# Rebuilding the filling of a diffusion transformer block and reordering its passes

### Which function is being tuned?

```python
mod = jax.nn.swish(c) @ w_mod + b_mod
sh_msa, sc_msa, g_msa, sh_mlp, sc_mlp, g_mlp = jnp.split(mod, 6, axis=1)
xn = _ln(x) * (1 + sc_msa[:, None, :]) + sh_msa[:, None, :]
qkv = xn @ w_qkv + b_qkv
qkv = qkv.reshape(B, N, 3, NH, HD).transpose(2, 0, 3, 1, 4)
q, k, v = (qkv[0], qkv[1], qkv[2])
q = _ln(q, g_q)
k = _ln(k, g_k)
attn = jax.nn.softmax(jnp.einsum('bhqd,bhkd->bhqk', q, k) * HD ** (-0.5), axis=-1)
o = jnp.einsum('bhqk,bhkd->bhqd', attn, v)
o = o.transpose(0, 2, 1, 3).reshape(B, N, H) @ w_proj + b_proj
x = x + g_msa[:, None, :] * o
xn2 = _ln(x) * (1 + sc_mlp[:, None, :]) + sh_mlp[:, None, :]
h = jax.nn.gelu(xn2 @ w1 + b1, approximate=True)
x = x + g_mlp[:, None, :] * (h @ w2 + b2)
```

### Which lines change?

It touches the order of nearly every engine's list.

- Filling: of the first LayerNorm's broadcast rows only those of sequence 0 are made by full products. Those of sequences 1 and 2 are picked out of the finished modulation rows by one product each (`row_product`). The rows of sequence 2 no longer come from DRAM. Modulation rows 2 and 3 are made ahead of the first qkv, rows 4 and 5 after the last. The waits on the split of the qkv weights are finer.
- Stacking: for the first two sequences six of the 18 transfers are issued by GpSimd, as soon as the high parts are there. The stack of sequence 0 is issued ahead of the store of the modulation rows.
- Passes: the second LayerNorm of sequence 0 is transposed in the middle of pass 1. The w1 split moves partly into the filling, the low part of w2 into pass 1. From pass 1 on, the q and k transposes follow the last `values`, the first LayerNorm's transpose comes before the projection, and the second LayerNorm's transpose after the last `up` and `down` of the pass.
- Hidden tiles have three buffers, and each `up` is issued one unit earlier. The second LayerNorm's split input has one buffer where it had two.

The diff, cut to its core (each line is shown with eight columns of indentation less):

```diff
+def xs(which, n):
+    return xs_early if which == 0 and n == 1 else xs_own[which]
+def stacked(n):
+    return 64 * min(n + 1, STACK_SPLIT) + 96 * max(n + 1 - STACK_SPLIT, 0)
+def stacked_high(n):
+    return 32 * min(n + 1, STACK_SPLIT)
+def score_bank(p, u):
+    return 6 if u == 1 and p != 1 else 2 if u % 2 == 0 else 0
...
-            stack_rows(sp, s_stk[k], k, 0, Q_HI, K_HI)
+            if n >= STACK_SPLIT:
+                stack_rows(sp, s_stk[k], k, 0, Q_HI, K_HI)
...
     sp.dma_start(cond[:, :, :], condT.rearrange("(k p) b -> p k b", p=KM)).then_inc(s_cond, 16)
+    load_mod(slice(0, 2 * H), s_mod1)
     load_x(0)
-    load_mod(slice(0, 2 * H), s_mod1)
     load_weights("qkv")
...
     load_weights("w1")
+    stack(0)
+    load_x(3)
     sp.wait_ge(s_rows, 6)
...
     sp.dma_start(mod_scratch[:, :, :], mod_rows[:, :, :]).then_inc(s_stored, 16)
+    sp.dma_start(raw_w2[:, :, :], w2.rearrange("(k p) n -> p k n", p=P)).then_inc(s_w2raw, 16)
     sp.wait_ge(s_stored, 16)
-    load_scale(0, 2)
-    load_x(3)
-    stack(0)
-    sp.dma_start(raw_w2[:, :, :], w2.rearrange("(k p) n -> p k n", p=P)).then_inc(s_w2raw, 16)
     load_scale(0, 3)
+    load_scale(1, 0)
+    load_residual(0)
     load_x(4)
-    load_residual(0)
-    load_scale(1, 0)
     load_gate2(0)
...
+        if p == 0:
+            stack(p + 1)
         if p + 4 < SEQS:
...
             load_x(p + 5)
+        if 0 < p < SEQS - 1:
+            stack(p + 1)
         if p + 1 < SEQS:
-            stack(p + 1)
...
+    def stack_high(n):
+        pool.wait_ge(s_qkh, BLOCKS * n + BLOCKS)
+        for k in range(BLOCKS):
+            pool.wait_ge(s_score, scored_before(n, k))
+            stack_rows(pool, s_stkh[k], k, 0, Q_HI, K_HI)
...
     ln_power(0, 1)
+    stack_high(0)
     ln_power(0, 2)
     for p in range(SEQS):
-        if p + 3 < SEQS:
+        if 0 < p < SEQS - 3:
+            ln_power(0, p + 3)
+        if p + 1 < STACK_SPLIT:
+            stack_high(p + 1)
+        if p == 0:
             ln_power(0, p + 3)
...
+    def row_product(dst, n, kind):
+        return nc.tensor.matmul(dst, ident[0:SEQS, n:n + 1].broadcast_to((SEQS, P)), mod_rows[:, kind, :], start=True, stop=True)
...
-    for n in range(2):
-        for kind in range(2):
-            last = mod_product(psum[:, 4 + 2 * n + kind, 0:H],
-                               lambda k, rows: silu[0:rows, k, n:n + 1].broadcast_to((rows, P)), kind)
-        last.then_inc(s_bcmm, 1)
+    for kind in range(2):
+        last = mod_product(psum[:, 4 + kind, 0:H], lambda k, rows: silu[0:rows, k, 0:1].broadcast_to((rows, P)), kind)
+    last.then_inc(s_bcmm, 1)
     for kind in range(2):
...
     ln_transpose(0, 0)
-    pe.wait_ge(s_w["qkv"], 1)
-    pe.wait_ge(s_scale[0], 32)
+    pe.wait_ge(s_rows, 2)
+    pe.wait_ge(s_scale[0], 16)
+    for kind in range(2):
+        last = row_product(psum[:, 4 + kind, 0:H], 1, kind)
+    last.then_inc(s_bcmm, 1)
+    pe.wait_ge(s_mod2, 32)
+    for kind in range(2, 4):
+        last = mod_rows_product(kind, kind - 2)
+    last.then_inc(s_rowmm, 1)
+    pe.wait_ge(s_w["qkv"], 2)
     for half in range(2):
         qkv(0, 0, half)
-    pe.wait_ge(s_rows, 2)
-    for half in range(2):
-        qkv(0, 1, half)
+    pe.wait_ge(s_rows, 4)
+    qkv(0, 1, 0)
     ln_transpose(0, 1)
-    pe.wait_ge(s_mod2, 32)
-    for kind in range(2, 4):
-        last = mod_rows_product(kind, 2 + kind)
-    last.then_inc(s_rowmm, 1)
+    qkv(0, 1, 1)
+    pe.wait_ge(s_scale[0], 32)
+    for kind in range(2):
+        last = row_product(psum[:, 4 + kind, 0:H], 2, kind)
+    last.then_inc(s_bcmm, 1)
     pe.wait_ge(s_v, 1)
...
         qkv(1, 0, half)
-    pe.wait_ge(s_rows, 4)
-    for kind in range(4, 6):
-        last = mod_rows_product(kind, kind)
-    last.then_inc(s_rowmm, 1)
     qk_transpose(0, 0)
     qk_transpose(0, 1)
-    pe.wait_ge(s_rows, 6)
+    pe.wait_ge(s_scale[0], 48)
     qk_transpose(0, 2)
...
         qkv(1, 1, half)
+    pe.wait_ge(s_v, 3)
+    for kind in range(4, 6):
+        last = mod_rows_product(kind, kind + 1)
+    last.then_inc(s_rowmm, 1)
     pe.wait_ge(s_v, 4)
...
         scores(p, 0)
-        if p >= 1:
+        if older:
             pe.wait_ge(s_xs[1], p)
...
         values(p, 0)
+        if p == 0:
+            pe.wait_ge(s_xs[0], 3)
         if older:
             pe.wait_ge(s_yg, TILES * (p - 1))
-        elif p == 0:
-            pe.wait_ge(s_xs[0], 3)
         scores(p, 3)
+        if p == 1:
+            pe.wait_ge(s_pg, TILES)
+            ln_transpose(1, 0)
         scores(p, 4)
-        if ahead:
+        if p == 1:
+            scores(p, 5)
+            values(p, 1)
+            scores(p, 6)
+            pe.wait_ge(s_xs[1], 1)
             qkv(p + 2, 0, 0)
-        scores(p, 5)
-        if ahead:
             qkv(p + 2, 0, 1)
-        values(p, 1)
-        scores(p, 6)
-        scores(p, 7)
+            scores(p, 7)
+        else:
+            if ahead:
+                qkv(p + 2, 0, 0)
+            scores(p, 5)
+            if ahead:
+                qkv(p + 2, 0, 1)
+            values(p, 1)
+            scores(p, 6)
+            scores(p, 7)
+        if p == 0:
+            values(p, 2)
+            pe.wait_ge(s_exp, UNITS * p + UNITS - 1)
+            qk_transpose(p + 1, 0)
+            qk_transpose(p + 1, 1)
         if ahead:
...
             qkv(p + 2, 1, 0)
-        values(p, 2)
+        if p >= 1:
+            values(p, 2)
         if ahead:
             qkv(p + 2, 1, 1)
-        if more:
+        values(p, 3)
+        if more and p >= 1:
             pe.wait_ge(s_exp, UNITS * p + UNITS - 1)
...
             qk_transpose(p + 1, 1)
-        values(p, 3)
         for t in range(TILES):
...
             up(m, 1)
+        if p + 3 < SEQS:
+            pe.wait_ge(s_qkl, BLOCKS * (p + 1) + BLOCKS)
+            ln_transpose(0, p + 3)
         project(p, 0)
...
         if mlp:
+            up(m, 2)
             down(m, 0)
-            up(m, 2)
+            up(m, 3)
             down(m, 1)
-        if p + 3 < SEQS:
-            pe.wait_ge(s_qkl, BLOCKS * (p + 1) + BLOCKS)
-            ln_transpose(0, p + 3)
-        if mlp:
-            up(m, 3)
+            up(m, 4)
             down(m, 2)
-        pe.wait_ge(s_pg, TILES * p + 2)
-        ln_transpose(1, p)
-        if mlp:
-            up(m, 4)
+            pe.wait_ge(s_pg, TILES * p + 2)
+            ln_transpose(1, p)
     last_m = SEQS - 1
...
     up(last_m, 1)
+    up(last_m, 2)
     pe.wait_ge(s_yg, TILES * last_m)
...
         down(last_m, i)
-        if i + 2 < MU:
-            up(last_m, i + 2)
+        if i + 3 < MU:
+            up(last_m, i + 3)
...
         mod_row(kind, kind)
+    ln_high(0, 0)
+    round_weights("qkv")
+    round_tail("qkv")
     first_scale(1)
-    act.wait_ge(s_centred, 1)
-    round_weights("qkv")
-    ln_high(0, 0)
-    round_tail("qkv")
+    act.wait_ge(s_rowmm, 2)
+    for kind in range(2, 4):
+        mod_row(kind, kind - 2)
     round_weights("proj")
...
     qkv_read(0, 0)
+    ln_high(0, 1)
     qkv_read(0, 1)
-    ln_high(0, 1)
-    act.wait_ge(s_rowmm, 2)
-    for kind in range(2, 4):
-        mod_row(kind, 2 + kind)
+    first_scale(2)
+    round_weights("w1")
     qkv_read(1, 0)
-    act.wait_ge(s_rowmm, 3)
-    for kind in range(4, 6):
-        mod_row(kind, kind)
     for i in range(BLOCKS):
...
     qkv_read(1, 1)
+    act.wait_ge(s_rowmm, 3)
+    for kind in range(4, 6):
+        mod_row(kind, kind + 1)
     ln_high(0, 2)
+    round_tail("w1")
     load_table(ACT.Exp)
-    act.wait_ge(s_stored, 16)
...
         m = p - 1
-        for u in range(6):
-            exp(p, u)
-        if ahead:
+        if p == 1:
+            for u in range(4):
+                exp(p, u)
+            ln_high(1, 0)
+            for u in range(4, 7):
+                exp(p, u)
             qkv_read(p + 2, 0)
-        for u in range(6, UNITS):
-            exp(p, u)
+            exp(p, 7)
+        else:
+            for u in range(6):
+                exp(p, u)
+            if ahead:
+                qkv_read(p + 2, 0)
+            for u in range(6, UNITS):
+                exp(p, u)
         if p == 0:
-            round_weights("w1")
-            round_tail("w1")
+            qk_high(p + 1, 0)
+            qk_high(p + 1, 1)
         if mlp:
...
         if more:
-            for i in range(BLOCKS):
+            for i in range(2 if p == 0 else 0, BLOCKS):
                 qk_high(p + 1, i)
         o_high(p)
+        if mlp:
+            gelu(m, 0)
+            gelu(m, 1)
+        if p + 3 < SEQS:
+            ln_high(0, p + 3)
         if p == 0:
...
         if mlp:
-            gelu(m, 0)
-            gelu(m, 1)
-            gelu(m, 2)
-        if p + 3 < SEQS:
-            ln_high(0, p + 3)
-        if mlp:
-            gelu(m, 3)
-        ln_high(1, p)
-        if mlp:
-            gelu(m, 4)
-        if more:
-            load_table(ACT.Exp)
+            for i in range(2, MU):
+                gelu(m, i)
+            if more:
```

(172 more changed lines are left out.)

44 lines of the change are left out of this document (21 added, 23 removed).

### Where does the old version spend its time?

How to read it: one execution, slowest core, us unless ns; L and a number is a source line. 1 busy time by engine, 2 the same in 40 slices (tenths; PEclk the granted TensorE clock), 3 DMA queues, 4 the chain that set the end, 5 groups by cost and what they waited for, 6 DMA issues and landing times.

```text
span 364.0 us, 6479 instructions
## 1 busy us (share of the span) xinstructions
PE 308.9 (85%) x2404; PEld 254.4 (70%) x2404; DVE 227.8 (63%) x552; ACT 206.5 (57%) x349; POOL 15.9 (4%) x30
## 2 busy tenths in 40 slices
PE   0948953996299999999999999999999889979995
PEld 0617542665166997699769976997699679759995
DVE  3464856049784877587758775877376768336532
ACT  6061541695358448844884488448844973764331
POOL 4000000000000000000000000000000000000000
PEclk9997995698659999999999999999999999999999
DMA  7980015674440446144603551145014514520010
GB/s 186 241 253 1 2 28 173 167 249 126 131 128 2 108 136 157 36 107 129 165 32 78 137 154 34 43 133 163 32 44 137 156 34 131 163 75 2 1 50 32
DMA packets 21194, 37.82 MB, mean 104 GB/s; under 512 B 3024, under 2 KB 13754, under 8 KB 21160
## 3 DMA queue, kind: packets, MB, share of 16 engines
q1 hardware_dynamic: 21160, 37.37, 37.1%
HBM read 19.01 MB, written 2.42 MB: 59 GB/s over the span
## 4 chain that ended last, share of the span: by engine, by line
PE 73%; DVE 9%; ACT 6%; issue 6%; DMA 4%; SPq 2%; DVEq 0%; ACTq 0%
PE psum L372 29%; PE psum L476 16%; PE psum L429 9%; PE psum L417 6%; PE psum L358 5%; PE psum L404 2%; PE psum L440 2%; PE psum L380 2%; DMA raw_mod<-in_b_mod 2%; ACT prob L686 1%; DMA qkT<-qk_parts 1%; SPq L211 1%; DVE qk_parts L899 1%; PE psum L382 1%; DVE o_lo L921 1%
## 5 line engine op out<-in xcount | busy, mean ns | idle before, releaser
L686 ACT ACTIVATE prob<-psum 128x1024 f32<-128x1024 f32 x64 | 62.6, 1020 | 13.2 <-PE psum L417 12.2
L702 ACT ACTIVATE hidden<-psum 128x512 f32<-128x512 f32 (+1 forms) x40 | 21.7, 543 | 46.8 <-PE psum L372 46.8
L476 PE MATMUL psum<-w_hi,hid_hi 128*128 128x288 f32 x144 | 43.4, 301 | 0.4 <-DVE hid_lo L947 0.3
L907 DVE COPY attn<-psum 128x256 f32<-128x256 f32 x32 | 13.5, 423 | 47.4 <-PE psum L429 47.1
L476 PE MATMUL psum<-w_hi,hid_lo 128*128 128x288 f32 x144 | 42.6, 296 | 0.0
L476 PE MATMUL psum<-w_lo,hid_hi 128*128 128x288 f32 x144 | 42.5, 295 | 0.0
L947 DVE TENSOR_TENSOR hid_lo<-hidden,hid_hi 128x512 fp32r<-128x512 f32 (+1 forms) x40 | 25.4, 636 | 21.5 <-ACT hid_hi L702 20.6
L417 PE MATMUL psum<-qkT 55*128 55x256 f32 x256 | 30.4, 342 | 9.2 <-DVE xs_tail_mlp L857 5.1
L429 PE MATMUL psum<-prob,v_ext 128*32 128x256 f32 x512 | 36.0, 401 | 1.3 <-ACT prob L686 1.2
L417 PEld LDWEIGHTS psum<-qkT 55*128 55x128 f32 x256 | 20.2, 205 | 23.7 <-issue 12.8
L372 PE MATMUL psum<-xs_hi_mlp,w_hi 128*128 128x256 f32 x144 | 30.9, 296 | 0.0
(11 more groups left out here) (133 smaller groups left out, 629.3 us busy)
## 6 DMA issues: line engine op xcount, KB each, us to landing
qkT<-qk_parts SPq DMA_DIRECT2D x144, 108.0 KB
x_ln<-in_x SPq DMA_DIRECT2D x8, 288.0 KB, 4.2
gate<-mod_scratch SPq DMA_DIRECT2D x16, 144.0 KB, 3.9
x_res<-in_x SPq DMA_DIRECT2D x8, 288.0 KB, 4.3
scale_rows_mlp<-mod_scratch SPq DMA_DIRECT2D x8, 288.0 KB, 4.5
out<-y SPq DMA_DIRECT2D x8, 288.0 KB, 2.2
scale_rows_qkv<-mod_scratch SPq DMA_DIRECT2D x6, 288.0 KB, 3.6
raw_mod<-in_w_mod SPq DMA_DIRECT2D x1, 1296.0 KB
```

The source lines that it names most:

```text
L476: last = nc.tensor.matmul(psum[:, t, 0:H], a[:, i % 2, tok], w[:, f, :], start=(f == 0 and n == 0), stop=(f == FT - 1 and n == 2))
L686: nc.scalar.activation(prob[:, u % 4, :].rearrange("p (c n) -> p c n", c=2), psum[:, score_bank(u):score_bank(u) + 2, :], ACT.Exp).then_in ...
L702: last = nc.scalar.activation(dst[:, i % 2, 0:n], psum[:, 4 + i % 2, 0:n], ACT.Gelu_apprx_tanh)
L907: nc.vector.tensor_copy(attn[:, g, :], psum[:, 4 + g % 2, 0:SEQ]).then_inc(s_attn, 1)
```

### How fast was the old version?

| quantity | before |
|---|---|
| time, median of 3 runs | 365.02 us (363.7 to 366.19) |
| profiled execution, its own time | 365.78 us |
| profiled execution, span | 364.0 us |
| TensorE busy (matmul) | 308.9 us, 85% |
| VectorE busy | 227.8 us, 63% |
| ScalarE busy | 206.5 us, 57% |
| GpSimd busy | 15.9 us, 4% |
| mean granted TensorE clock | 0.943 of full |

### What did the forecast say?

TensorE was taken to set the end, nearly full from the second pass on, so gains could come only from filling and the first two passes: 365 - 12 - 8 + 2 = 347 us, range 340 to 356.

### Did it help?

Change in run time: -0.71%.

| quantity | before | after |
|---|---|---|
| time, median of 20 runs each | 364.71 us (362.37 to 366.58) | 363.77 us (359.52 to 366.53) |
| ratio of the undisturbed runs | | 0.9929, 95% interval 0.9903 to 0.9954 |
| profiled execution, its own time | 365.78 us | 360.76 us |
| profiled execution, span | 364.0 us | 358.9 us |
| TensorE busy (matmul) | 308.9 us | 312.7 us |

By this ratio the change gains 0.7%, where 5% was forecast. The ratio leaves out the five slowest executions (365.5 us and above) as disturbed; by the medians of all 20 the change gains 0.3%.

What follows compares the result with a forecast made beforehand.

Steps and rivals of the forecast that it cites:

- Filling, 12 us: In the filling, qkv 5 us earlier from fewer products, 7 us more without the DRAM store; 12 us gained.
- Pass 0, 8 us: In pass 0, the 5.9 us z_mlp wait, its transposes and split leave the path; w1 split moves away; 8 us gained.
- Later passes, 2 us lost: Steady passes: attn wait of 3.8 us hidden, second LayerNorm's exposed split costs about 5 us over six; net 2 lost.
- The rival that the early gain would be given back in any case: Raised after the traces: later passes give back the early gain whatever their order; about 360 to 364 us; no chance stated.
- The strongest way to the other side: Exposed split behind ScalarE's table load, 2 us in seven passes, plus w2 wait in pass 1: about 370 us; slower 0.02.
- The w2 wait: In the slower case, pass 1 waits for the w2 split that moved into it; no separate size given.

### Why the prediction of 347 us was wrong: the clock behind a gap had no term

The main cause of the measured outcome (0.7% faster, where 5% was forecast): the change puts the transpose of the second LayerNorm at the end of each pass. TensorE then waits 1.49 us in each of six passes for the split of its result, 0.65 us before, and behind that wait the granted clock often falls to half. In the profiled execution it fell in five of six passes, and the 18 products behind the wait took 4.11 us instead of 2.59 each time: 7.6 us. Without them that execution's 360.8 us would have been about 353 us (an estimate), inside the range of 340 to 356 us.

That the clock takes this time, and not the wait alone, is shown by one run: with TensorE kept busy through part of the gap by repeated products, and the split no earlier, the clock stayed full from that gap on, the kernel took 356.86 us, 0.9768 of the kernel before instead of 0.9929, and a pass took 35.97 us instead of 37.5. With the transpose ahead of the last down, where neither this wait nor the fall is left, it took 347.72 us, 0.9521 of the kernel before. With the transpose put behind the last up and nothing else changed in the kernel before, that kernel took 373.93 us instead of 365.34.

The clock is the largest part of the miss and not all of it. The prediction had 18 us gained, and the profiled executions differ by 5.1 us. Of the 12.9 us between, the filling lacks 1.9, pass 0 lacks 4.3, pass 1 lacks 2.3, and the part from pass 2 on lacks 4.5: the falls cost 7.6 us there, and without them it would have come out 3.1 us better than forecast. The prediction's terms, one by one:

- *Filling, 12 us.* It gave 10.1 us (first score product at 52.34 instead of 62.48 us). The first qkv product came 5.5 us earlier, against 5 forecast, but by another sum. The products ahead of the first transpose fell from 36 to 24, which was to save 4.2 us and saved 1.3. The forecast took one price for all 36. But products start 480 ns apart at first and 242 to 247 ns apart later, and those that went are twelve of the faster kind; besides, 21 ran at the slow spacing, that of the half clock, where 14 had before. Twelve products fewer at 245 ns (2.9 us saved) and seven more at 480 instead of 245 ns (1.6 us lost) make the 1.3. An earlier start (7.01 instead of 8.81 us, with the modulation weights loaded first) and a shorter way from the transposes to the first qkv product (2.4 us) gave the rest. Later, the stack of sequence 0 was issued 12.4 us earlier, but the last transfer in the chain took 6.9 us to land instead of 4.2, and TensorE waited 5.5 us for it instead of 1.6.
- *Pass 0, 8 us.* It gave 3.7 us. The 5.9 us wait for z_mlp went, but two new ones came: 4.8 us for the first LayerNorm of sequence 3, whose power stood on GpSimd behind six stacking transfers (3.0 us), and 3.9 us for its split. With the power ahead of the transfers the first of them fell to 3.5 us.
- *Pass 1* was given no term and lost 2.3 us: 39.8 us instead of 37.5. The trace shows the moved transposes (0.7 us) now inside it, a new wait of 1.2 us for ScalarE's read of v, and 0.84 us more of the wait at its end.
- *Later passes, 2 us lost.* This is the step that failed: "about 5 us over six passes. Net about 2 us lost." The wait was sized well (0.84 us more, six times). Against it, the wait for attn fell by 3.3 of the 3.8 us that were named, and waits for o_tail fell by 1.6 us more. The prediction priced the gap by its length and left out the half clock behind it. Passes 2 to 6 together lost 7.3 us in the profiled execution, and the last pass and the tail gained 0.8. Without the 7.6 us of the clock this part would have gained 1.1 us: passes 2 to 4 gain 0.4 us each, passes 5 and 6 lose 0.25 and 0.75 us, and the last pass and the tail gain 0.8.

The prediction of 347 us does not become right by the run of 347.72 us with the transpose ahead of the last down. Filling, pass 0 and pass 1 gave 11.1 us there instead of 20, and the rest gained 7.1 us instead of losing 2. Two misses of 9 us cancel; that is luck.

The profiled execution is one of the faster ones, at 360.76 us. Those at 363 us and above had a mean granted clock of 0.925 or lower, and in which stretches they lost it no trace shows. The clock had already fallen at five of the six pass starts, so a sixth fall explains at most 1.5 of the 2.5 to 5.8 us by which they are slower. The filling is a likely place for the rest, though not shown: in two other runs with the same code there, the first qkv products ran at 0.52 or 0.53 and pass 0 began 3.3 and 4.6 us later. The rival that the early gain would be given back in any case fell too: with the later passes in their old order the kernel took 356.47 us.

The strongest way to the other side was said to be a 2 us cost in each of seven passes and a wait for the w2 split. The first half was nearly right: a fall and the longer wait cost 1.52 + 0.84 = 2.36 us at each of five pass starts. But the reason was not the table load that it named, which ended at 198.94 us, just before the rounding started at 199.02. The w2 wait did not come.

### What carries over to other kernels?

A short wait on a TensorE that is otherwise full can cost more than its length: look at the granted clock and at the duration of the same matmuls behind it, before and after. When a product's input goes through two other engines and back, keep independent matmuls behind the step that starts this trip; the order "transpose, down" instead of "down, transpose", with the same step brought forward on ScalarE and VectorE, was worth about 15 us here (0.9521 of the kernel before instead of 0.9929). When single executions of one kernel spread, compare their mean clocks first, and look at the spacing of the first products too: the stretch ahead of the first clock record, up to 17.3 us here, counts as full in that mean.

### What did the runs show of the hardware?

The same wait of 1.49 us was followed by a fall of the clock in five of six passes of one execution, and in one of six of another kernel with the same wait. A wait of 0.65 us between the same score products was followed by none in the six passes of the kernel before. The clock rose again during the products behind the wait, while TensorE worked without a pause. At the start of the kernel, the same kind of product started 480 ns apart for the first 14 of 36 in the kernel before and for the first 21 of 24 in the changed one, and 242 to 247 ns apart from then on, without a pause between; the profile has no clock record for the slow stretch and shows 1.00 there, but at a recorded 0.50 products of this kind start 480 ns apart too. The Trainium skill, page "TensorE: Matmul & The Clock Gate", Part 1, says that the throttled clock is the default state and that activity releases it, and that how many products run slow differs from run to run of one kernel. The traces agree with both. In the changed kernel the slow products stand at the start of the kernel or behind gaps (0.57 over 4 us behind the wait of 1.49 us). And the filling of the changed kernel ran its first 21 of 24 products slow in its own trace, and only the first 11 in the trace with repeated products in the gap.

Also unexpected: the same code at the start of the kernel ran from 20 to 30 us at a clock of 1.00 in two executions, 0.84 in one, and 0.52 or 0.53 in two others. In those last two TensorE had waited 1.4 or 1.7 us for a transfer just before, a wait that the two at 1.00 did not have, and pass 0 began 3.3 and 4.6 us later than in the changed kernel's own trace (55.65 and 56.91 instead of 52.34 us). And useless products made a kernel 1.6% faster.
